# A shorter normalisation chain and a new order at the joints of an image, in a two-layer convolution and linear-attention kernel

## What was changed

Four things change. The second normalisation's chain is rewritten: for the last block ScalarE takes only the squares, VectorE takes the sum; one TensorE product replaces two; and fewer VectorE steps stand around the root, for all normalisations. At the fold, the first query product (first half) goes ahead of the last key sum, the second half behind it, and the query's ReLU ahead of the masking of the folded weights. Between images, the last three statistics and the next image's whole normalisation chain go ahead of the last two output sums and the last quotients, and TensorE's products for it ahead of the last transposition. One load is issued ahead of a store, and the tile of the group means lies in PSUM bank 0 instead of 2.

```diff
-        GN_BANK, SHIFT_BANK = 2, 6
+        GN_BANK, SHIFT_BANK = 0, 6
@@ sync
                 next_load(LOADS[1] - 1, 1)
+                next_load(LOADS[0] - 1, 0)
                 store(NB - TAIL, 1)
-                next_load(LOADS[0] - 1, 0)
@@ scalar, sum_x1
-                    nc.scalar.activation(unread[:, :], xa, ACT.Identity, bias=gn_neg[:, h:h + 1],
-                                         accum_out=x1_sums[:, 0, h, bass.ds(b, 1)])
-                    act.drain()
+                    if not (isinstance(b, int) and b == NB - 1):
+                        nc.scalar.activation(unread[:, :], xa, ACT.Identity, bias=gn_neg[:, h:h + 1],
+                                             accum_out=x1_sums[:, 0, h, bass.ds(b, 1)])
+                        act.drain()
@@ vector, groupnorm_end
-                if meanwhile is not None:
-                    meanwhile()
+                groupnorm_root(n)
+            def groupnorm_x1(n):
+                nc.vector.tensor_reduce(x1_tot[:, :, :], x1_sums[:, :, :, :], mybir.AxisListType.X, ALU.add).then_inc(gn_in, 2)
+                dve.wait_ge(gn_mm, 2 * n + 2)
+                far, square = ps[:, GN_BANK, 0:2], ps[:, GN_BANK, 2:4]
+                nc.vector.tensor_scalar(gn_dev[:, :], far, 1.0 / PIX, None, ALU.mult)
+                nc.vector.tensor_scalar(gn_avg[:, :], square, 1.0 / PIX, GN_EPS, ALU.mult, ALU.add)
+                dve.drain()
+                nc.vector.tensor_tensor(gn_mean[:, :], gn_mean[:, :], gn_dev[:, :], ALU.add)
+                nc.vector.tensor_tensor(gn_dev[:, :], gn_dev[:, :], gn_dev[:, :], ALU.mult)
+                dve.drain()
+                nc.vector.tensor_tensor(gn_var[:, :], gn_avg[:, :], gn_dev[:, :], ALU.subtract).then_inc(gn_in, 1)
+                groupnorm_root(n)
+            def groupnorm_root(n):
+                nc.vector.tensor_scalar(gn_neg[:, :], gn_mean[:, :], -1.0, None, ALU.mult)
                 dve.wait_ge(gn_root, n + 1)
                 nc.vector.tensor_tensor(gn_t[:, :], gn_r0[:, :], gn_r0[:, :], ALU.mult)
                 dve.drain()
-                nc.vector.tensor_tensor(gn_t[:, :], gn_t[:, :], gn_var[:, :], ALU.mult)
-                dve.drain()
-                nc.vector.tensor_scalar(gn_t[:, :], gn_t[:, :], -0.5, 1.5, ALU.mult, ALU.add)
-                dve.drain()
-                nc.vector.tensor_tensor(gn_rstd[:, :], gn_r0[:, :], gn_t[:, :], ALU.mult)
-                dve.drain()
-                nc.vector.tensor_scalar(gn_neg[:, :], gn_mean[:, :], -1.0, None, ALU.mult)
-                nc.vector.scalar_tensor_tensor(gn_shift[:, :], gn_mean[:, :], -1.0, gn_rstd[:, :],
-                                               ALU.mult, ALU.mult).then_inc(gn_ready, 1)
+                nc.vector.scalar_tensor_tensor(gn_t[:, :], gn_t[:, :], -0.5, gn_var[:, :], ALU.mult, ALU.mult)
+                dve.drain()
+                nc.vector.scalar_tensor_tensor(gn_rstd[:, :], gn_t[:, :], 1.5, gn_r0[:, :], ALU.add, ALU.mult)
+                dve.drain()
+                nc.vector.tensor_tensor(gn_shift[:, :], gn_neg[:, :], gn_rstd[:, :], ALU.mult).then_inc(gn_ready, 1)
@@ vector, image: behind the first layer's last block
                 add_rows(NB - 1, 1)
+                dve.drain()
+                ends = x1_sums[:, 0, :, NB - 1]
+                nc.vector.tensor_reduce(ends, X[:, :, PIX - BP:PIX], mybir.AxisListType.X, ALU.add)
+                dve.drain()
+                nc.vector.scalar_tensor_tensor(ends, gn_mean[:, :], -float(BP), ends, ALU.mult, ALU.add)
+                dve.drain()
                 dve.wait_ge(x1_summed, NB * (i + 1))
-                nc.vector.tensor_reduce(x1_tot[:, :, :], x1_sums[:, :, :, :], mybir.AxisListType.X, ALU.add)
...
-                groupnorm_end(2 * i + 1)
+                groupnorm_x1(2 * i + 1)
@@ vector, image: the fold
                 nc.vector.tensor_copy(kxt_sb[:, :, :].rearrange("p h m -> p (h m)"), ps[:, FOLD_BANK + 1, :]).then_inc(fold_in, 1)
+                q_relu(0, 0)
                 dve.wait_ge(fold_mm, 2 * i + 2)
...
-                q_relu(0, 0)
@@ vector, image: the end
-                for t in (NB - 2, NB - 1):
-                    if t == NB - 2:
-                        q_relu(NB - 1, 1)
-                    divide(t, t % 2)
-                    add_output(t - 1)
-                    if not last:
-                        for b in ((NB - 6, NB - 5) if t == NB - 2 else (NB - 4,)):
-                            stat_loaded(i + 1, b, b // 2, b % 2)
+                q_relu(NB - 1, 1)
+                divide(NB - 2, 0)
+                add_output(NB - 3)
                 if not last:
+                    for b in (NB - 6, NB - 5, NB - 4):
+                        stat_loaded(i + 1, b, b // 2, b % 2)
                     groupnorm_start()
-                if last:
-                    add_output(NB - 1)
-                else:
-                    groupnorm_end(2 * i + 2, lambda: add_output(NB - 1))
+                    groupnorm_end(2 * i + 2)
+                add_output(NB - 2)
+                divide(NB - 1, 1)
+                add_output(NB - 1)
@@ tensor
+            def groupnorm_x1(n):
+                pe.wait_ge(gn_in, 3 * n + 2)
+                mm(ps[:, GN_BANK, 0:4], gmean[:, :], x1_tot[:, :, :].rearrange("p s h -> p (s h)"),
+                   start=True, stop=True).then_inc(gn_mm, 2)
...
-                groupnorm(2 * i + 1)
+                groupnorm_x1(2 * i + 1)
...
-                kx_add(PAIRS - 1, 1)
...
                 q_of(0, 0, 0)
+                kx_add(PAIRS - 1, 1)
+                q_of(0, 0, 1)
...
-                q_of(0, 0, 1)
                 pe.wait_ge(fold_in, 3 * i + 2)
...
-                pe.wait_ge(fold_in, 3 * i + 3)
...
-                    if not first(t, 1):
+                    if first(t, 1):
+                        pe.wait_ge(fold_in, 3 * i + 3)
+                    else:
                         pe.wait_ge(ratio_ready, NB * i + t)
...
-                turn(NB - 1, 1)
                 if not last:
                     groupnorm(2 * i + 2)
+                turn(NB - 1, 1)
```

More of the change, by code:

```diff
@@ L113, in two_block_kernel @@
         x1_tot = sb("x1_tot", [P, 2, HALVES])
-        x1_sq = sb("x1_sq", [P, HALVES])
         unread = sb("unread", [P, BP], BF16)
@@ L567, in groupnorm_start, with groupnorm_end @@
                 ins.then_inc(gn_in, 1)
-            def groupnorm_end(n, meanwhile=None):
+            def groupnorm_end(n):
                 dve.wait_ge(gn_mm, 2 * n + 1)
@@ L735, in image @@
                 add_rows(NB - 1, 1)
-                dve.wait_ge(x1_summed, NB * (i + 1))
-                nc.vector.tensor_reduce(x1_tot[:, :, :], x1_sums[:, :, :, :], mybir.AxisListType.X, ALU.add)
-                dve.drain()
-                nc.vector.tensor_scalar(x1_tot[:, :, :], x1_tot[:, :, :], 1.0 / PIX, None, ALU.mult)
-                dve.drain()
[L741 to L744, removed]
-                groupnorm_end(2 * i + 1)
+                dve.drain()
[4 more added lines that the diff above has]
+                dve.drain()
+                dve.wait_ge(x1_summed, NB * (i + 1))
+                groupnorm_x1(2 * i + 1)
                 nc.vector.memset(xt_sb[:, :, :, CH:XO], 1.0)
@@ L788, in image, with q_relu @@
                 k_sum(PAIRS - 1, 1)
+                def q_relu(t, par):
+                    if not first(t, 2):
+                        dve.wait_ge(num_mm, NB * i + t - 1)
+                    for h in range(HALVES):
+                        dve.wait_ge(qz_read, 2 * (NB * i + t) + h + 1)
+                        nc.vector.tensor_scalar(q_sb[:, par, h, :], ps[:, QZ_BANK + h, :], q_bias[:, h:h + 1], 0.0,
+                                                ALU.add, ALU.max).then_inc(q_relu_ready, 1)
                 dve.wait_ge(kx_done, PAIRS * (i + 1))
@@ L806, in image @@
                 ins.then_inc(fold_in, 1)
[L809 to L817, removed]
                 def divide(t, par):
```

## The program it belongs to

```python
x = x + _L0_conv_ref(_gn(x), w1, b1, wd, bd, w2, b2)   # per-pixel 3x3 kernels, made from the image
x = x + _L1_conv_ref(_gn(x), Wq, bq, Wk, bk, Wv, bv)   # linear attention:
    q = softplus(proj(Wq, bq)); k = softplus(proj(Wk, bk)); v = proj(Wv, bv)
    kv = einsum('bpmn,bpcn->bpmc', k, v)
    norm = 1.0 / einsum('bpnc,bpc->bpn', q, sum(k, axis=-1) + EPS)
    out = einsum('bpnm,bpmc,bpn->bpcn', q, kv, norm)
```

## Baseline

| what | value |
| --- | --- |
| median of 3 runs | 7013.47 us |
| profiled execution, its own time | 7014.11 us |
| profiled execution, span | 7012.1 us |
| TensorE matmul busy | 6545.1 us, 93% |
| VectorE busy | 5866.2 us, 84% |
| ScalarE busy | 4323.7 us, 62% |
| GpSimd busy | 3438.3 us, 49% |
| chain that ended last | TensorE 70%, VectorE 10%, issue 10%, GpSimd 6% |

### One profiled run, no edit

The page is one execution under the profiler, slowest core; times in us unless marked ns, Lnnn a source line. Parts: engine busy times, 40 slices in busy tenths (PEclk is TensorE's granted clock), DMA queues, the critical chain, the costliest instruction groups (busy, mean ns, idle before and its releaser), DMA issues.

```text
span 7012.1 us, 149010 instructions
## 1 busy us (share of the span) xinstructions
PE 6545.1 (93%) x44836; PEld 5353.0 (76%) x44836; DVE 5866.2 (84%) x8722; ACT 4323.7 (62%) x8225; POOL 3438.3 (49%) x3076
## 2 busy tenths in 40 slices
PE   5989989899898998989989899898998989989999
PEld 4878678786787867878678786787867877678776
DVE  7988889888898888988889888898788987889876
ACT  3756656666565665656556566575666656666565
POOL 4960369603695036950369404794047930479203
PEclk9999999999999999999999999999999999999999
DMA  3000320004200041000410005100051000500002
GB/s 101 0 3 0 120 82 0 3 0 132 70 0 3 0 139 63 0 3 0 150 52 0 3 0 158 43 0 3 9 159 34 0 3 9 168 24 0 4 6 90
DMA packets 149013, 286.54 MB, mean 41 GB/s; under 512 B 9331, under 2 KB 10358, under 8 KB 148854
## 3 DMA queue, kind: packets, MB, share of 16 engines
q1 hardware_dynamic: 143142, 273.54, 12.2%
q10 hardware_dynamic: 5712, 11.01, 0.5%
HBM read 139.29 MB, written 134.22 MB: 39 GB/s over the span
## 4 chain that ended last, share of the span: by engine, by line
PE 70%; DVE 10%; issue 10%; POOL 6%; DMA 1%; DVEq 1%; ACT 1%; POOLq 0%; SPq 0%; ACTq 0%
PE ps L1068 13%; PE ps L1041 12%; PE ps L1023 10%; DVE arena L690 8%; PE ps L952 7%; PE ps L1103 6%; PE ps L925 5%; POOL place L343 4%; PE ps L1031 3%; PE ps L1114 3%; PE ps L944 3%; PE ps L1020 2%; PE ps L904 2%; PE ps L913 2%; POOL arena L356 1%
## 5 line engine op out<-in xcount | busy, mean ns | idle before, releaser
L690 DVE TENSOR_TENSOR arena<-ps,arena 128x512 f32<-128x512 f32 (+2 forms) x2176 | 2367.7, 1151 | 1.4 <-issue 1.4
L382 POOL TENSOR_TENSOR arena<-arena 128x512 f32<-128x512 f32 x512 | 650.5, 1271 | 3040.1 <-DVE arena L816 2730.3
L343 POOL TENSOR_TENSOR place<-arena 128x768 f32<-128x768 f32 x1024 | 1867.2, 1823 | 522.8 <-DVE arena L690 503.0
L1041 PE MATMUL ps<-arena 128*128 128x257 f32 x4096 | 977.6, 381 | 14.8 <-DVE arena L770 14.8
L1068 PE MATMUL ps<-X,place 128*128 (+1 forms) x2048 | 936.9, 600 | 10.0 <-DVE arena L816 10.0
L952 PE MATMUL ps<-turns,arena 128*128 128x128 f32 x5120 | 746.7, 277 | 173.7 <-POOL arena L356 173.7
L952 PE MATMUL ps<-turns,place 128*128 128x128 f32 x6144 | 847.0, 274 | 0.2
L1023 PE MATMUL ps<-wk_parts,arena 128*128 128x256 f16 x6144 | 826.3, 275 | 0.0
L1041 PEld LDWEIGHTS ps<-arena 128*128 128x128 f32 x4096 | 736.2, 190 | 102.1 <-DVE arena L770 18.4
L952 PEld LDWEIGHTS ps<-turns,arena 128*128 128x128 f32 x5120 | 588.0, 144 | 266.9 <-POOL arena L356 222.5
L466 ACT ACTIVATE arena<-ps,k_unscale 128x512 f32<-128x512 f32 x512 | 351.8, 687 | 678.7 <-PE ps L1023 640.5
(11 more groups left out here) (125 smaller groups left out, 10316.1 us busy)
## 6 DMA issues: line engine op xcount, KB each, us to landing
out_dram<-X SPq DMA_DIRECT2D x256, 512.0 KB, 3.3
X<-x_in SPq DMA_DIRECT2D x235, 512.0 KB, 4.2
arena<-x_in ACTq DMA_DIRECT2D x21, 512.0 KB, 4.8
X<-arena SPq DMA_DIRECT2D x21, 512.0 KB, 4.2
place<-wqv_in SPq DMA_DIRECT2D x8, 512.0 KB, 3.5
arena<-wk_in SPq DMA_DIRECT2D x1, 256.0 KB
turns<-turns_in SPq DMA_DIRECT2D x1, 192.0 KB
w_s<-w2t_in SPq DMA_DIRECT2D x1, 144.0 KB
```

Source lines behind the costliest of these rows:

```text
L343: ins = nc.gpsimd.tensor_tensor(sums[:, r % 2, :, :], prod[:, r, 0:KW, :], prod[:, r, KW:2 * KW, :], ALU.add)
L382: nc.gpsimd.tensor_tensor(q_sb[:, par, h, :], q_sb[:, par, h, :], q_act[:, par, h, :], ALU.add).then_inc(q_ready, 1)
L690: return nc.vector.tensor_tensor(prod[:, r, lo:lo + n, :].rearrange("p (r k) (g c) -> p r k g c", r=rows, c=GC), ps[:, W_BANK + r // 2, w: ...
L1041: ins = mm(ps[:, KX_BANK + h, 0:XO], k_sb[:, par, t, h * P:(h + 1) * P], xt_sb[:, par, t, :], start=(first(u, 1) and t == 0), stop=(isinst ...
```

## On the chip

The edit hardly moved the run time (-0.45%).

After the change the kernel takes 6981.06 us (median of 5 runs, 6977.9 to 6982.67); the kernel before takes 7012.97 us (median of 5, 7008.27 to 7014.81). The ratio is 0.9955, 95% interval 0.994 to 0.9969: 32 us or 0.45% less, inside the range and 1 us from the forecast 6982 us.

What follows compares the result with a forecast made beforehand. The prediction took chained engine waits at three joints of each image, not steady stages, to set what the change could save. 27 + 11 - 7 = 31 us less gave 6982 us, range 6962 to 7000.

Steps and rivals of the forecast that it cites:

- All three terms: Per-joint forecasts: second normalisation 27 us gained, fold 11 us gained, between images 7 us lost.
- the largest: Second normalisation, eight times: fewer ScalarE passes, one round trip and several small steps less; about 3.4 us per image, 27 us.
- The fold: Key sum and query products: first query product fills TensorE's 1.63 us wait, next queries start earlier; 1.4 us per image, 11 us.
- perhaps run faster: At the fold: the next queries, 5.40 us at the lower clock, might also take less time; no size set.
- Between images: Seven boundaries: root some 3 us earlier, but TensorE's way back follows a last transposition; loss of 1 us each, 7 us.
- The feared case: Boundaries: late last store delays next tail, 7 us lost each; with half the other gains 7043 us; slower by over 0.2%: 0.05.

## Review

### Why the prediction was right

All three terms had the right sign, and the largest was nearly the right size. That the sum came within 1 us is luck: joint by joint, the traces give gains of 29.1 and 17.9 us where 27 and 11 were forecast, and losses of 9.8 us where 7 were, 37 us in all instead of 31. The two traces' spans differ by 36.0 us, the medians by only 31.9, because the execution profiled after the change is 3 us faster than its median and the one before 1 us slower.

**The main cause** is the second normalisation's shorter chain. With that part alone the kernel took 6985.03 us beside 7015.48 us, 30.5 us less, nearly as much as the whole change's 32; in the trace the joint shrank from 69.2 to 40.3 us over eight images. The forecast counted 3.4 us an image, 27 us; measured were 3.6 us, 29 us. Its own parts, 1.7 us for ScalarE's two passes, 1.4 us from the sum to the variance and two steps of 0.24 us behind the root, add up to 3.6; in the first image they measured 1.7, 1.7 and 0.3 us. Moving the last block's sum to VectorE alone brought the joint from 8.65 to 6.88 us an image, so 14.3 of the 29 us are the two passes that ScalarE no longer makes while all others wait; the rest is one TensorE round trip and several small steps less. The reasoning behind it held: every engine waits for this chain, so what is cut from it is cut from the time.

**The fold** was forecast at 1.4 us an image, 11 us. With its new order alone the kernel took 14.6 us less, and in the trace of the whole change the joint is 17.9 us shorter. The step that was mis-sized is "perhaps run faster", for which no time was set: the new order is worth 1.5 us an image at equal clock, 12 of the 17.9 us and near the forecast, but the granted clock then makes it 3.2 us, 1.7 us or nothing, and the other 6 us come from it. In the trace of the whole change five images ran the fold at a mean granted clock of 1.00 (13.8 us), two at 0.80 (16.9 us) and one in between (15.3 us); before, all eight stood at 17.0 us with one stretch at the lower level. The two levels are 1.2 and 2.4 GHz. In the old order TensorE sat idle for 1.63 us ahead of the last key sum, worked through the small products of the fold, sat idle again for 1.24 us, and the clock fell within a microsecond of the start of the first full query products; only a part of their 5.40 us ran at the lower level. Why it falls in one image and not in the next, and why for longer, no run here shows; that it fell in three images of the profiled execution and not in more is luck. The Trainium skill, "TensorE: Matmul & The Clock Gate", Part 1 on the clock gate, says that the same kernel can meet a different number of slow products from one run to another, by the gate's phase at the kernel's start. No run here shows that phase; what the trace shows is 13.8 and 16.9 us for the same instructions in neighbouring images.

**Between images** a loss of 7 us was forecast; in the trace of the whole change it is 8.6 us at the boundaries and 1.2 us behind the last image. The reason given was the right one: TensorE's way back to the top of the image loop stands behind its last transposition, where before it was hidden behind the normalisation. It costs 2.9 to 3.2 us at each of six returns, 18.1 us in all, so that the next image's first product came 1.3 to 1.8 us later there, counted from the quotients of block 29, and 0.7 us earlier at the one boundary without a return. Written out as two images in each turn, the kernel took 6968.35 us, 12.7 us less, and the four boundaries that lost their return became 14.3 us shorter in the traces. Put alone on the kernel before, this part made it 16.4 us slower, 13.0 us of it at the boundaries; with the old order put back here and the rest of the change kept, it took 6972.04 us, some 9 us less than the whole change. That ScalarE starts the next image about 3 us earlier buys nothing at a return, since TensorE isn't there to use its rows. The Trainium skill, "Advanced Engine Details and Errata", section Control Flow Timing, gives a branch as about 51 ns, a compare-and-branch as about 108 ns; those are single instructions, and the 3 us of an image's return are far more than either. What they consist of no run here shows.

**The feared case**, the late last store holding up the next image's tail, didn't come: VectorE's first step on the next image waited for TensorE's weights, 8.2 to 10.3 us at the seven boundaries, and not for the placing of the tail.

What the forecast didn't foresee is the 1.2 us behind the last image: there is no next normalisation there to move ahead, and the output sum of block 30 simply stands ahead of the last quotients. With the old order between images put back, the end was 1.2 us shorter again.

### What to carry to other kernels

Where all engines wait on one chain of small tiles, cut the chain: the last piece of a reduction goes to whichever engine is idle, and every round trip and drained step removed there is removed from the time, while busy shares don't show it. Before work is moved behind a critical result, look at what each engine must still do after it: the return to the top of a long loop cost under 1 us while it was hidden (34.1 to 34.6 us for a boundary with it, 33.7 for the one without), and when it was not it cost more than the earlier result gave back. Judge the parts of a change one by one; this one is some 8 us faster without its third part.

### What the runs showed of the hardware

At a return to the top of the image loop TensorE stood 2.9 to 3.2 us, ScalarE 2.4 to 2.6 us and VectorE 1.8 to 2.0 us in the kernel after the change, without waiting for anything that the profile shows; VectorE stood 3.7 us in the kernel before, and why it was longer there isn't shown. At a boundary where the next image's instructions simply follow, TensorE and VectorE go on without a gap.

Runs of one kernel can differ by more than a part of such a change is worth: the kernel with the last block's sum on VectorE took 6987.72 to 7010.32 us in ten runs, and the mean granted clock of TensorE was 0.985 in the fastest and 0.981 in the slowest, the others between them and nearly in order. Gains of a few microseconds are therefore better read from the windows of one joint, at equal clock, than from medians.
